# Two-stage layer on eight cores: attention with one product a head, gate and up by seven block products, transposed down projection

## The edit

The layernorm takes its sums from VectorE's statistics instruction, and blocks are turned by a DMA with transpose, in the layernorm and in the heads, instead of matmuls by the identity. Exponentials use one fixed shift, so one exponential of each score serves both softmaxes. `scale` multiplies each row block of it by the sum of both reciprocals on VectorE, and one product a head (`product`) is left. It is delayed by a head and mixed with the next head's scores and with a part of the projection (heads 0 to 10) or of the gate and up work (heads 11 to 15). Eight of the 64 inner tiles of gate and up are done as plain products between other work. The other 56 are done in pairs with all 1,024 tokens as a 2 x 2 block product in seven block products (`matrix`, 56 matmuls of 512 columns), with sums of weight blocks made on VectorE (`weight_sums`) and of results on VectorE (`combine`). The down projection is turned, weights stationary, and reads each weight once for all tokens, in two chunks of 32 inner tiles. The matmuls of 512 columns are then: projection 1,024, scores 768, one product a head 512, plain gate and up 512, seven-product part 56 x 56 = 3,136, output projection 512, down 2,048, in all 8,512. Before, they were 1,024, 768, 1,024 (two products), 4,096 (gate and up), 512 and 2,048, in all 9,472.

```diff
-                    for kk in range(4):
-                        k = grp * 4 + kk
-                        mm = t.matmul(
-                            PS[:, bank * 512 + kk * 128: bank * 512 + (kk + 1) * 128],
-                            xn_t[tb % 2][:, 128 * k:128 * (k + 1)], ident[:, :],
-                            start=True, stop=True)
-                    mm.then_inc(sem["xn_turned"], 1)
...
+PLAIN = 8
+PAIRS0 = 12
+PAIRS1 = 16
+AHEAD = 20
+LAST_PROJ = 10
+Y_DIRECT = 10
...
+            fill_step(32 * 4)
+            proj_step(16 * 8)
+            fill_step(32 * 2)
+            proj_step(16 * 12)
...
+            for h in range(NH):
+                for s in range(24):
+                    i = 24 * h + s
+                    if s == 0:
+                        t.wait_ge(sem["q_hi_set"], h + 1)
+                    elif s == 8:
+                        t.wait_ge(sem["rt_own_in"], 16 * (h + 1))
+                    elif s == 16:
+                        t.wait_ge(sem["q_lo_set"], h + 1)
+                    if i >= 2:
+                        t.wait_ge(sem["exp_done"], i - 1)
+                    elif i == 0:
+                        t.wait_ge(sem["fuse_set"], 6)
+                    jt = 8 + s % 8 if s < 16 else s - 16
+                    first = 8 if s < 8 else 0
                     for n in range(2):
+                        mm = t.matmul(PS[:, 1024 * (s % 2) + 512 * n:1024 * (s % 2) + 512 * (n + 1)],
+                                      q[:, 128 * jt:128 * (jt + 1)],
+                                      rnT[:, first + 4 * n:first + 4 * n + 4, :],
+                                      start=True, stop=True)
+                    mm.then_inc(sem["sc_done"], 1)
+                    if s == 3 and h >= 1:
+                        spread(h - 1)
+                    if s < 16 and h <= LAST_PROJ:
+                        proj_step(4)
+                    elif s < 16:
+                        fill_step(4)
+                    if h >= 1 and 6 <= s <= 21:
+                        product(h - 1, s - 6)
+                    if s >= 17:
+                        if s == 17:
+                            t.wait_ge(sem["exp_done"], 24 * h + 16)
+                            if h <= LAST_PROJ:
+                                t.wait_ge(sem["rn_set"], AHEAD + 4 * h + 3)
+                            else:
+                                t.wait_ge(sem["gt_set"], 6 + 2 * (h - 11) + 2)
+                        for jb in ((s - 17,) if s < 23 else (6, 7)):
+                            for rb in range(8, 16):
+                                col = 512 * cs_bank(h) + jb
+                                mm = t.matmul(PS[:, col:col + 1], E[:, rb, 128 * jb:128 * (jb + 1)],
+                                              ones[:, 0:1], start=(rb == 8), stop=(rb == 15))
+                        if s == 23:
+                            mm.then_inc(sem["cs_done"], 1)
...
+            def spread(h):
+                t.wait_ge(sem["diag_set"], h + 1)
+                if h >= 1:
+                    t.wait_ge(sem["y_set"], h)
+                else:
+                    t.wait_ge(sem["rn_set"], 18)
+                for jb in range(8):
+                    mm = t.matmul(PS[:, 2048 + 128 * jb:2048 + 128 * (jb + 1)], ones[:, :],
+                                  diag[:, jb, :], start=True, stop=True)
+                mm.then_inc(sem["bc_done"], 1)
+            def product(h, p):
+                t.wait_ge(sem["scaled"], 16 * h + p + 1)
+                jt = ORDER[p]
+                for n in range(2):
+                    mm = t.matmul(PS[:, 2048 + 512 * n:2048 + 512 * (n + 1)],
+                                  rn[:, h % 10, jt, :], E[:, jt, 512 * n:512 * (n + 1)],
+                                  start=(p == 0), stop=(p == 15))
+                mm.then_inc(sem["av_done"], 1)
...
+            def blocks(bank, left, cols, first=False, last=False):
+                for k in range(8):
+                    mm = t.matmul(PS[:, 512 * bank:512 * (bank + 1)], left(k), cols(k),
+                                  start=(first and k == 0), stop=(last and k == 7),
+                                  skip_group_check=True)
+                return mm
+            def matrix(m):
+                r = ring_of_matrix(m)
+                w, sums = raw[r % 3], sw[m % 2]
+                a, b, c = 3 * (m % 2), 3 * (m % 2) + 1, 3 * (m % 2) + 2
+                pair = m // 2
+                t.wait_ge(raw_ld[r % 3], 16 * (r // 3 + 1))
+                if m < 2:
+                    t.wait_ge(sem["xs_set"], 5)
+                    t.wait_ge(sem["s_set"], 14 + 2 * m)
+                elif m in (2 * PAIRS0, 2 * PAIRS0 + 1):
+                    t.wait_ge(sem["part_set"], 16)
+                elif m % 2 == 0:
+                    t.wait_ge(sem["c11_set"], m - 1)
+                else:
+                    t.wait_ge(sem["f11_set"], pair)
+                blocks(b, lambda k: w[:, 0, k, :], lambda k: xs[:, 1, k, :], first=True).then_inc(sem["mm_done"], 1)
+                t.wait_ge(sem["sw_set"], m + 1)
+                blocks(a, lambda k: sums[:, 3, k, :], lambda k: xo[:, k, 0:512], first=True).then_inc(sem["mm_done"], 1)
+                blocks(c, lambda k: sums[:, 4, k, :], lambda k: xs[:, 0, k, :], first=True).then_inc(sem["mm_done"], 1)
+                t.wait_ge(sem["t0_set"], m + 1)
+                blocks(b, lambda k: sums[:, 2, k, :], lambda k: xo[:, 8 + k, 512:1024]).then_inc(sem["mm_done"], 1)
+                t.wait_ge(sem["t_set"], m + 1)
+                blocks(a, lambda k: w[:, 3, k, :], lambda k: xs[:, 2, k, :], last=True).then_inc(sem["mm_done"], 1)
+                t.wait_ge(sem["u_set"], m + 1)
+                blocks(c, lambda k: sums[:, 0, k, :], lambda k: xs[:, 3, k, :], last=True).then_inc(sem["mm_done"], 1)
+                t.wait_ge(sem["a21_set"] if m % 2 == 0 else sem["f21_set"], pair + 1)
+                blocks(b, lambda k: sums[:, 1, k, :], lambda k: xs[:, 4, k, :], last=True).then_inc(sem["mm_done"], 1)
+            def down(n):
+                r = ring_of_down(n)
+                bank = D_BANKS[n % 4]
+                pairs = PAIRS0 if n < 16 else PAIRS0 + PAIRS1
...
+                    if n % 16 == 0 and k == 30:
+                        t.wait_ge(sem["f11_set"], pairs)
+                    for half in range(2):
+                        mm = t.matmul(PS[:, 512 * (bank + half):512 * (bank + half + 1)],
+                                      wd[r % 3][:, k, :], fuse[:, k, 512 * half:512 * (half + 1)],
+                                      start=(k == 0), stop=(k == 31))
+                mm.then_inc(sem["dn_done"], 1)
+            for m in range(2 * PAIRS0):
+                matrix(m)
+            for n in range(16):
+                down(n)
+            for m in range(2 * PAIRS0, 2 * (PAIRS0 + PAIRS1)):
+                matrix(m)
+            for n in range(16, 32):
+                down(n)
...
+            def scale(h, p):
+                jt = ORDER[p]
+                v.scalar_tensor_tensor(E[:, jt, :], rbc[:, :], rR[h % 2][:, jt:jt + 1], E[:, jt, :],
+                                       ALU.add, ALU.mult).then_inc(sem["scaled"], 1)
...
+            def weight_sums(m, part_no):
+                r = ring_of_matrix(m)
+                w, dst = raw[r % 3], sw[m % 2]
...
+                        v.wait_ge(sem["so_done"], 16)
+                    v.tensor_tensor(bass.AP(dst, 2048, [[5120, 128], [1, 2048]]),
+                                    bass.AP(w, 1024, [[4096, 128], [1024, 2], [1, 1024]]),
+                                    bass.AP(w, 0, [[4096, 128], [3072, 2], [1, 1024]]), ALU.subtract)
+                elif part_no == 1:
+                    v.tensor_tensor(dst[:, 4, :, :], w[:, 0, :, :], w[:, 3, :, :], ALU.add)
+                else:
+                    v.tensor_tensor(dst[:, 0:2, :, :], w[:, 0:2, :, :], w[:, 2:4, :, :],
+                                    ALU.add).then_inc(sem["sw_set"], 1)
+            def combine(m):
...
+                v.wait_ge(sem["mm_done"], done + 2)
+                v.wait_ge(sem["t0_set"], m + 1)
+                v.tensor_tensor(T, PS[:, a:a + 512], T, ALU.subtract).then_inc(sem["t_set"], 1)
+                v.wait_ge(sem["mm_done"], done + 3)
+                v.wait_ge(sem["t_set"], m + 1)
+                v.tensor_tensor(U, PS[:, c:c + 512], T, ALU.add).then_inc(sem["u_set"], 1)
+                if ahead is not None:
+                    weight_sums(ahead, 0)
+                if up:
+                    v.wait_ge(sem["mm_done"], done + 4)
+                    v.wait_ge(sem["a21_set"], pair + 1)
+                    v.scalar_tensor_tensor(fuse[:, i1, 512:1024], PS[:, b:b + 512], suv[:, s1:s1 + 1],
+                                           g[:, 3, :], ALU.mult, ALU.mult).then_inc(sem["f21_set"], 1)
+                if ahead is not None:
+                    weight_sums(ahead, 1)
+                v.wait_ge(sem["mm_done"], done + 5)
+                if up:
```

(197 more changed lines are left out.)

1217 lines of the change are left out of this document (607 added, 610 removed).

## The computation

```python
xn = layernorm(x)                                  # x: (4, 2048, 2048)
w = (xn @ W.T).reshape(B, T, 16, 128).transpose(0, 2, 1, 3)
q, k, v = rms_norm(w, g1), rms_norm(w, g2), rms_norm(w, g3)
att = einsum('bhid,bhjd->bhij', q, k) / sqrt(128)
score = softmax(att, axis=-1) + softmax(att, axis=-2)
s = einsum('bhij,bhjd->bihd', score, v).reshape(B, T, C) @ W
gate = silu((xn @ w_gate) * s_gate)                # int8 weights, 2048 x 8192
up = (xn @ w_up) * s_up
ffn = ((gate * up) @ w_down) * s_down              # int8 weights, 8192 x 2048
out = x + s * silu(ffn)
```

## The kernel as it stood

| | us |
|---|---|
| median of 3 runs | 3206.24 |
| range of the runs | 3190.72 to 3446.28 |
| span of the profiled execution (slowest core) | 3186.3 |
| spans of its 8 cores | 3151.2 to 3186.3 |
| TensorE busy / ScalarE busy / VectorE busy | 2462.6 / 774.0 / 559.9 |
| mean granted TensorE clock, slowest core | 0.863 |

### One profiled run, no edit

The page is one execution under the profiler, slowest core; times in us unless marked ns, Lnnn a source line. Parts: engine busy times, 40 slices in busy tenths (PEclk is TensorE's granted clock), DMA queues, the critical chain, the costliest instruction groups (busy, mean ns, idle before and its releaser), DMA issues.

```text
span 3186.3 us, 28784 instructions; the slowest of 8 cores (3151.2 to 3186.3 us)
## 1 busy us (share of the span) xinstructions
PE 2462.6 (77%) x11176; PEld 1024.2 (32%) x11176; DVE 559.9 (18%) x1171; ACT 774.0 (24%) x1306; POOL 137.6 (4%) x221
## 2 busy tenths in 40 slices
PE   2787776676676766669999998767759999977675
PEld 0333322222222222224444443322324444422232
DVE  0222221221221212201212121010022212100101
ACT  2555545536446355300101010000000101000000
POOL 0000000000000000000000000111100000011010
PEclk8888877777777777879999999988979999988897
DMA  8111000000000000061433333556643333255664
GB/s 172 40 53 40 14 1 1 1 1 1 1 1 1 1 1 1 4 115 73 179 159 151 141 141 150 202 194 238 211 169 141 143 156 159 106 198 199 223 211 145
DMA packets 56295, 329.12 MB, mean 103 GB/s; under 512 B 4961, under 2 KB 4961, under 8 KB 43873
## 3 DMA queue, kind: packets, MB, share of 16 engines
q0 software_dynamic: 48384, 285.23, 25.9%
q1 hardware_dynamic: 7778, 42.05, 3.6%
HBM read 197.24 MB, written 12.58 MB: 66 GB/s over the span
## 4 chain that ended last, share of the span: by engine, by line
PE 61%; DMA 16%; ACT 10%; issue 8%; DVE 5%; ACTq 0%; POOL 0%; DVEq 0%; POOLq 0%; SPq 0%
PE PS L314 14%; PE PS L320 14%; DMA wdb<-wd_in 11%; PE PS L339 9%; PE PS L182 8%; PE PS L250 5%; ACT Ei L563 4%; PE PS L268 4%; PE PS L285 3%; ACT escr L571 3%; PE PS L231 3%; DMA whT<-wt_in 2%; DVE vv L397 1%; DMA ws_lo<-ws_in 1%; DMA wub<-wu_in 1%
## 5 line engine op out<-in xcount | busy, mean ns | idle before, releaser
L339 PE MATMUL PS<-wdb,fuse 128*128 128x512 bf16 x2048 | 513.5, 413 | 208.0 <-DMA wdb<-wd_in 183.8
L314 PE MATMUL PS<-xnT_lo,wgb 128*128 128x512 bf16 x2048 | 467.7, 382 | 37.7 <-DMA wub<-wu_in 37.7
L320 PE MATMUL PS<-xnT_lo,wub 128*128 128x512 bf16 x2048 | 462.9, 379 | 0.0
L231 PE MATMUL PS<-rnT,rnTq 128*128 128x512 bf16 x768 | 302.6, 528 | 160.1 <-ACT escr L571 75.0
L339 PEld LDWEIGHTS PS<-wdb,fuse 128*128 128x128 bf16 x2048 | 208.5, 104 | 513.0 <-issue 324.9
L563 ACT ACTIVATE Ei<-PS,nMu 128x1024 bf16<-128x1024 f32 x256 | 286.4, 1121 | 69.4 <-PE PS L231 67.9
L314 PEld LDWEIGHTS PS<-xnT_lo,wgb 128*128 128x128 bf16 x2048 | 201.4, 98 | 284.6 <-issue 46.2
L595 ACT ACTIVATE guscr<-PS,sgv 128x512 f32<-128x512 f32 x128 | 88.1, 688 | 812.5 <-PE PS L320 812.5
L320 PEld LDWEIGHTS PS<-xnT_lo,wub 128*128 128x128 bf16 x2048 | 200.4, 98 | 241.6
L458 DVE TENSOR_SCALAR guscr<-PS,suv 128x512 f32<-128x512 f32 x128 | 96.1, 751 | 712.7 <-ACT guscr L595 712.7
L231 PEld LDWEIGHTS PS<-rnT,rnTq 128*128 128x128 bf16 x768 | 70.6, 112 | 385.7 <-issue 370.1
(11 more groups left out here) (88 smaller groups left out, 1291.8 us busy)
## 6 DMA issues: line engine op xcount, KB each, us to landing
wdb<-wd_in POOLq DMA_DIRECT2D x128, 1024.0 KB, 5.3
wgb<-wg_in POOLq DMA_DIRECT2D x32, 2048.0 KB, 7.4
wub<-wu_in POOLq DMA_DIRECT2D x32, 2048.0 KB, 11.8
x_t<-x_in SPq DMA_DIRECT2D x16, 1024.0 KB, 5.3
whT<-wt_in POOLq DMA_DIRECT2D x8, 1024.0 KB, 17.3
xr_t<-x_in SPq DMA_DIRECT2D x8, 1024.0 KB, 11.7
out<-outs_t SPq DMA_DIRECT2D x8, 1024.0 KB, 4.4
ws_lo<-ws_in POOLq DMA_DIRECT2D x4, 1024.0 KB, 12.4
```

What stands on the lines that cost most here:

```text
L231: mm = t.matmul(PS[:, pofs + 512 * n: pofs + 512 * (n + 1)], rnTq[:, 128 * rb:128 * (rb + 1)], rnT[:, 512 * n:512 * (n + 1)], start=True, ...
L314: t.matmul(PS[:, pg:pg + 512], wgb[wbi][:, k, 128 * ib:128 * (ib + 1)], xnT_lo[:, k, 512 * sp:512 * (sp + 1)], start=(k == 0), stop=(k == 15))
L320: mm = t.matmul(PS[:, pg + 512:pg + 1024], wub[wbi][:, k, 128 * ib:128 * (ib + 1)], xnT_lo[:, k, 512 * sp:512 * (sp + 1)], start=(k == 0), ...
L339: mm = t.matmul(PS[:, tb2 * 2048 + 512 * n:tb2 * 2048 + 512 * (n + 1)], fuse[:, ic, 256 * tp + 128 * tb2:256 * tp + 128 * (tb2 + 1)], wdb[ ...
```

## Forecast, written ahead of the run

TensorE was taken as full in gate and up, idling at a lower clock elsewhere. First stage 190, heads 655, output projection 130, seven-product part 735, down 450 and 20 for the rest made 2,180 us, range 2,070 to 2,340.

## Timing with the edit

Change in run time: -34.1%.

The changed kernel took 2,102.6 us (median of 4 runs, 2,094.8 to 2,117.4) against 3,246.3 us for the kernel before in the same comparison. The ratio is 0.659, with a 95% interval of 0.653 to 0.665, so it is clearly faster. In some executions, which raise the median of before too, the cores of one die ran at a lower clock than those of the other and took longer; the ratios and the times of the experiments leave these out. The forecast was 2,180 us, range 2,070 to 2,340.

What follows compares the result with a forecast made beforehand.

Steps and rivals of the forecast that it cites:

- 41 us a head: Heads: TensorE 32 us and ScalarE about 35 us, nearly full and in lockstep, plus VectorE's scalings; 655 us in all.
- ScalarE's 35 us: Heads: 24 exponentials of 1.12 + 0.21 us and four squares take ScalarE about 35 us a head.
- the allowance of 6 us for the lockstep: Heads: TensorE and ScalarE in lockstep, with VectorE's 16 scalings as third chain, raise ScalarE's 35 us to 41.
- the wait for weights: Down: w_down read once instead of four times, so the wait of 184 us goes; 2,048 matmuls take 450 us.
- the stretch by VectorE: Seven-product part: VectorE's sums beside 12.2 us of matmuls make 13.1 us a matrix, 735 us in all.
- The term of 10.6 us: Seven-product part: VectorE's sums per matrix, estimated from its busy time in these stages of the kernel before.
- the step that failed: First stage: 512 matmuls, 113 us, behind the load of x and the first turns, about 190 us.
- output projection (10): Output projection with the last head's product: 130 us, some 30 us gained.
- the 20 us set aside: Whole kernel: start, chunk changes and the last store take 20 us.
- The strongest way to the other side: Lockstep gaps halve TensorE's clock: heads 65 us, matrices 25 us each, about 3,250 us; held unlikely, slower 0.01.

## Looking back

### Why the prediction was right

**Main cause.** The kernel is a third faster mainly because TensorE no longer waits, and then runs at full clock. Its idle time fell from 724 to 198 us of the span, 526 of the 1,093 us gained, and its busy time from 2,463 to 1,896 us, the other 567. Of that busy time only about 250 us are work that is gone: 960 fewer matmuls of 512 columns at 0.216 us, 207 us, and the small turning matmuls, which are 47 us of before's busy time (groups of 24.8 and 22.7 us). The other 310 us are, by this estimate, mostly matmuls that ran at a mean clock of 0.86 before and at 0.98 now. Two runs show the two largest pieces: with a head's scalings and product put back behind its own scores a head costs 21 us more, 339 us over 16 heads, and in the old kernel half of the loads of w_down left out bring 216 us. The stages, before and after in us: first stage 423 and 275, heads 934 and 570, output projection 160 and 120, gate and up 904 and 679, down 765 and 449.

**Heads: sign right, 5 us a head too dear.** The prediction took 41 us a head: TensorE 32, ScalarE 35, and some 6 more, since three engines in lockstep would not reach the time of the fullest one. A head took 35.9 us, against 57.8 before, although it carries 64 matmuls that it did not have. TensorE was busy for 538.8 of 570 us (33.7 a head) and ScalarE for 469.9 (29.4), so the period is that of the fullest engine plus 2 us, and the fullest is TensorE. Two terms were mis-sized. ScalarE's 35 us added up 1.12 us for an exponential and 0.21 for the read of its sum, but in the trace the read ends under the next exponential, and in a row they start 1.09 us apart:

```profile
443.93 1.12 ACT L849 ACTIVATE E<-PS,shift 128x1024 bf16<-128x1024 f32 x1
444.93 0.21 ACT L849 ACTIVATION_READ_ACCUMULATOR E<-PS,shift 128x1 f32 x1
445.02 1.12 ACT L849 ACTIVATE E<-PS,shift 128x1024 bf16<-128x1024 f32 x1
```

The old kernel showed it too: for the same 24 exponentials a head, ScalarE's busy time in its heads was 475.0 us, 29.7 a head. And the allowance of 6 us for the lockstep was 2.

The runs separate the parts. With a head's scalings and product put back behind its own scores, a head took 57.1 us, almost as before the change, and the clock of the heads fell from 0.99 to 0.80; the whole kernel took 2,441 us, in one run. With the other work put ahead of the scores in one burst a head took 42.9 us, and the kernel about 2,220. With the product made twice a head took 41.1 us, and the kernel 2,189. So the delay by one head is the largest part, 21 us a head, and the mixing and the single product bring 7 and 5. These are prices of single steps with the others in place, and they don't add up to the whole. The turns by DMA instead of on TensorE have no run of their own in the heads.

**Why the clock matters.** In the run without the delay TensorE sits idle for 14 us a head (220 of 911 us in all), most of it behind VectorE's scalings, and the granted clock of the heads is 0.80, a mixture of 1.2 and 2.4 GHz. Within one head of it, from the spread of the reciprocals to the end of the next scores (the columns are those of the stages above; the last but two is the clock):

```profile
441.70:450.40 8.70, 5.06 (x16) 1.34 (x17) 7.42 (x7) 0.00 (x0) 0.00 (x0) 0.51 0.08 29
450.40:464.20 13.80, 7.14 (x25) 1.76 (x26) 13.03 (x11) 0.00 (x0) 0.00 (x0) 0.99 0.00 0
464.20:468.00 3.80, 3.80 (x12) 1.37 (x11) 1.28 (x1) 1.53 (x3) 0.00 (x0) 0.59 0.01 2
468.00:487.00 19.00, 18.86 (x89) 8.35 (x86) 5.21 (x13) 18.32 (x32) 3.17 (x3) 1.00 0.07 15
491.40:499.80 8.40, 4.81 (x48) 2.51 (x49) 2.47 (x6) 5.64 (x10) 0.03 (x1) 0.50 0.26 64
```

The clock is at the lower level around the two longest waits, 3.3 us for the reciprocals (it ends at 441.76) and 2.9 us for the first scaling, and was there already ahead of the next such pair, at 491.4 us, behind waits of up to 0.81 us for exponentials. Between the products TensorE waits up to 0.60 us at a time; there the clock is high, and it is low again at their end (0.59 from 464.2 us on). In the run with the burst TensorE is busy for 575.7 of 669 us, in a head read from its trace no wait is longer than 1.2 us, and the clock of the heads stays at 0.98. The same matmuls are busy for 691 us at 0.80 and for 539 us at 0.99. The Trainium skill, page "TensorE: Matmul & The Clock Gate", section "HAM oscillation — how this bites in real kernels", says that repeated waits between bursts of matmuls make the clock fall and rise again each time. The run without the delay agrees: 0.51, 0.99, 0.59, 1.00 and 0.50 within one head.

**Down: right.** 450 us was forecast for w_down read once, and its two parts took 449. The step named was the wait for weights. With half of the loads left out of the old kernel and nothing else changed, its down matmuls with their waits fell from 721.5 to 505.0 us, and the old kernel's ratio was 0.934. That is 216 of the 316 us that down gained, by half of the loads where the change leaves out three in four. Of the other 100 the traces show where they lie: about 49 are the ends of the parts, behind the last down matmul (34 us, with a wait for the next gate and up weights, and 23 before, 0 and 8 now), and about 50 are further idle and busy time of the down matmuls. No run separates what the remaining loads and the turned form have in these 50.

**Seven products: sign right, the stretch by VectorE did not come.** The prediction held that VectorE's sums, about 10.6 us a matrix, would stretch TensorE's 12.2 us to 13.1, 735 us in all. The stage took 679, 56 less. The trace has 24 matrices in 290 us, 12.1 us each, with no idle time, and VectorE at 178 / 24 = 7.4 us. With plain products in place of the seven, VectorE had 36 us of work in the 24 matrices, and TensorE's time for one matmul was the same 0.216 us, so the sums cost TensorE nothing. The term of 10.6 us was too high as well; the prediction doesn't say how it was made. An fp32 operation of 2,048 elements on VectorE took 2.29 us in the kernel before, and the sums of weights, in bf16, take 1.22 us:

```profile
L679 DVE TENSOR_TENSOR sw<-raw 128x2048 bf16<-128x2048 bf16 x56 | 68.0, 1215 | 212.0 <-DMA raw<-wg_in 212.0
```

The Trainium skill has a rule for this in "VectorE: DVE Perf Modes", section "What auto-detection actually checks": an operation all of whose tensors are 16-bit with unit steps handles two elements at once. The trace agrees, 0.59 ns an element against 1.12. With plain products in place of the seven the kernel took about 2,224 us, with a ratio to before of 0.696 against 0.659; the matrices themselves account for 100 of the 122 us, which is what leaving out one product in eight is worth here. Of the 225 us by which the gate and up stages shrank, 110 us (512 matmuls at 0.216 us) had moved into the first stage and the heads.

**First stage: the step that failed.** 190 us was forecast and 275 measured (261 in the mean of the cores). The prediction set 113 us of matmuls, without a gap, behind 77 us for the load of x and the first turns, and gave the turns by DMA no price, since no row of before had one. The first matmuls of the stage came at 97 us, and then 118.6 us of them took 178. Eight turns in a row, 15 us each in the median of their issue, were the chain up to 157 us:

```profile
28.80 3.92 SPq L931
32.83 19.18 SPq L931
52.10 25.51 SPq L931
77.70 15.45 SPq L931
93.25 10.59 SPq L931
103.93 14.25 SPq L931
118.27 21.72 SPq L931
140.09 17.44 DMA xo<-xn_t
157.53 0.24 issue
157.77 16.13 PE PS L267 x64
```

The turns share the DMA engines with the loads. With 12 of the 16 loads of x left out a turned block landed after 6.8 us instead of 26.0 in the median, the heads began at 213 us instead of 275 (206 instead of 261 in the mean of the cores), and the kernel took 2,035 us. So about 62 of the missing 85 us come with the loads of x, by this sharing as far as the chain shows; the cause of the other 23 stays open.

**Sum.** The first stage was 85 us too low. Heads (85), seven products (56), output projection (10), down (1) and the 20 us set aside were too high, 172 together. The errors cancel in part: 172 less 85 are the 87 us between the sum and the profiled span of 2,093. So that the sum came within 4% of the median of 2,102.6 us is in part luck. The strongest way to the other side, a clock near half speed, did not come: the granted clock was 0.984 over the span. The output projection, 40 us shorter, has no run of its own. Of the 148 us that the first stage gained, 110 are 512 matmuls fewer; no run takes the rest apart.

### What to carry to other kernels

When TensorE waits inside a chain of small steps on other engines, delay that chain by one iteration and put independent matmuls beside it. Here the delay alone was worth 21 us of 57 a head. Price such a pipelined stage by its fullest engine plus little (2 us of 36 here), and take an engine's time from its busy row in a stage rather than from a sum of durations that can overlap. Count the bytes of a weight stream per matmul: half of the loads of w_down cost 216 us in waits and clock. Give a DMA turn a price with the traffic beside it. To order the turns ahead of the large loads would be the next thing to try; no run here did.

### What the runs showed of the hardware

- A turn of 128 x 2,048 bf16 by DMA took 11.2 us of all 16 DMA engines beside loads of x and of weights, 5.2 us beside weights alone, and 3.2 us nearly alone (35.4% of 36 us for 2.10 MB in the first stage's last part), by the time of its packets. It moves in packets under 512 B, 15,148 of them for 3.82 MB.
- TensorE held 0.216 us a matmul of 512 columns at a granted clock of 1.00 for 290 us without a gap, with the same clock on all eight busy cores, and a mean clock of 0.99 to 1.00 from 845 us to the end.
- With 14 us of idle time a head, in the head that was read in two waits of about 3 us and many up to 0.81 us, the heads' mean clock was 0.80; with 6 us a head, in waits up to 1.2 us in the head that was read, it was 0.98. The two runs differ in the amount and in the shape of the idle time, and do not say which of them decides.
- ScalarE's read of a sum (0.19 to 0.21 us behind an exponential of 1.12 us) overlaps with the next exponential: in a row they start every 1.09 us.
